# Scores, row sums and projections of a chunked attention with more, narrower matmuls

## The chip, the cores and the metric

The kernel runs as one program on one core of a Trainium2 chip. The metric is the device time of one launch in microseconds (us). Every matmul here is in fp32; in the profile each fp32 matmul stands as two weight loads and two matmul records (a transpose as one of each), so "8 matmuls" of the program are 16 records.

## What is computed

For 4096 tokens of 128 channels (2 batches of 2048) the reference normalises each token and adds two branches to the input. The shapes that matter, in short:

```python
xn = layernorm(x)
# attention within chunks of 64 tokens, 16 heads of 8 channels
q, k, v = split(xn @ w_attn.T); q, k = rope(q), rope(k)
p = softmax(q @ k.T / sqrt(8))            # per chunk and head: 64 x 64
attn = (p @ v) @ w_proj.T
# mixture of 8 experts, two chosen for each token
ffn = sum(w_e * (gelu(xn @ W1_e + b1_e) @ W2_e + b2_e) for e in top2(xn @ gate_w + gate_b))
out = x + attn + ffn
```

## The kernel before

Tokens are worked on in 32 tiles of 128 (two chunks each). The order is written out by hand: `everything` steps n from -2 to 35, and in each step four parts; each engine's block calls its own `attention(n, part)` and `experts(k)` from the same loop, so all engines see one order, and semaphores join them. In step n the attention works on several tiles at once: scores of tile n-1 (parts 0 and 1), transposes of the probabilities of tile n-2 (part 2), weighted sums of tile n-3 and the output projection of tile n-4 (part 3). All 71 expert slots (128 token rows of one expert each) run in one block after the attention of step 20, between its parts; a few rotary (rope) steps and projections of late token pairs are spread among them. So there are three long stretches: attention steps up to 20, the experts, attention steps from 21 on.

On TensorE, whose lines the change touches, one tile of attention is:

- `project` (L386 to L391): queries and keys of a pair of tiles: two matmuls (one for each of q and k), 128x128 weights, 256 token columns each, into PSUM tile `qk_ps`. VectorE reads it for the rope.
- `scores` (L438 to L448): heads are split as 4 groups (g, 32 partitions each) times 4 masks (j): ScalarE has written four copies of the keys, `km`, each with all but one head of every group zeroed. For a group g and a chunk c, one matmul with 64 columns of rotated queries as weights (32 partitions) takes all four masks as 256 moving columns. Groups 0 and 2 go first, then, behind a semaphore of the first half's own last matmul (`s_half`), groups 1 and 3. Eight matmuls fill `s_ps`, 128 x 1024.
- L477: eight transposes of the 128x1024 probabilities into `t_ps`.
- L495: sixteen matmuls with 32 weight columns and 64 moving columns for the weighted values, and L501: eight with 32 weight columns (of ones) and 128 moving columns, for the sums of the softmax. Both rotate over the four column groups of `y_ps`.
- L508: the output projection; L458: the values of a later tile.

VectorE takes the row maximum of `s_ps` (L883), subtracts it into `probs` (L887, `sub_done`), later inverts the sums (L895), adds a finished tile to `acc` (L899) and scales (L905). `s_ps` has one buffer, so `scores` of the next tile waits for `sub_done`, and the next maximum waits for `s_done` of those scores:

```python
wait_from(pe, sub_done, n - 1)
scores(n - 1, (0, 2)).then_inc(s_half, 1)
...
dve.wait_ge(s_done, n)
dve.tensor_reduce(mx[:, :], s_ps[:, :, :], AX.X, ALU.max).then_inc(max_done, 1)
```

Of the kernel before, what the change touches and what calls it, by code (L numbers as in the profile page):

```python
# [26 lines left out]
P = 128  # L27
# [3 lines left out]
HEADS, CHUNK = 16, 64  # L31
HD = C // HEADS
NJ, NG = 4, 4
GRP = NJ * HD
# [24 lines left out]
K_SUM = K_START + SLOT_TILES  # L59
# [32 lines left out]
def build(nc, x, w_attn, w_proj, gate_w, gate_b, w1, b1, w2, b2, consts, out):  # L92
    with ExitStack() as ctx:
        def sb(name, shape, dt=F32):
            return ctx.enter_context(nc.sbuf_tensor("sb_" + name, shape, dt))
# [8 lines left out]
        kc = sb("consts", [P, K_ALL])  # L104
        acc = sb("acc", [P, TILES, C])
        xn = sb("xn", [P, TILES, ROW])
        xnT = sb("xnT", [P, TOKENS])
        wall = sb("expert_weights", [P, E, W_ALL])
        wqk = sb("wqk", [P, 2, P])
# [47 lines left out]
        km = sb("km", [P, 2, NJ, 2 * P])  # L157
# [4 lines left out]
        pT = sb("probsT", [P, 2, NJ * 2, P])  # L162
# [15 lines left out]
        qk_ps = ctx.enter_context(nc.psum_tensor("qk_ps", [P, 4, P], F32))  # L178
        qk2_ps = qk_ps[:, :, :].rearrange("p (s u) c -> p s (u c)", s=2)
        v_ps = ctx.enter_context(nc.psum_tensor("v_ps", [P, 4, P], F32))  # L180
        s_ps = ctx.enter_context(nc.psum_tensor("s_ps", [P, NJ * NG, CHUNK], F32))
        t_ps = ctx.enter_context(nc.psum_tensor("t_ps", [P, 8, P], F32))
        y_ps = ctx.enter_context(nc.psum_tensor("y_ps", [P, 4, P], F32))
# [57 lines left out]
        def wait_from(eng, semaphore, value):  # L241

            if value > 0:
                eng.wait_ge(semaphore, value)

        def rot_of(pair):

            return rot[:, pair % 2, :, :] if pair < LATE_PAIR else rot_late[:, pair - LATE_PAIR, :, :]
# [134 lines left out]
        def _(pe):  # L383
            ident = kc[:, K_ID:K_ID + P]

            def project(pair):  # L386

                wait_from(pe, prod_done, pair)
                for s in range(2):
                    mm = pe.matmul(qk2_ps[:, s, :], wqk[:, s, :], xnT[:, 2 * pair * P:2 * (pair + 1) * P], start=True, stop=True)  # L390
                mm.then_inc(qk_done, 1)  # L391

            pe.wait_ge(consts_in, 16)
# [3 lines left out]
            for g in range(TILES // 4 + 1):  # L397
                if g < TILES // 4:
                    if 4 * g < BY_DVE:
                        pe.wait_ge(xn_ready, 4 * g + 4)  # L400
                    else:
                        pe.wait_ge(last_xn_ready, 4 * g + 4 - BY_DVE)

                    wait_from(pe, xnT_ready, g - 1)
                    for u in range(4):
                        mm = pe.transpose(t_ps[:, 4 * (g % 2) + u, :], xn[:, 4 * g + u, 0:C], ident)
                    mm.then_inc(xnT_done, 1)
                if g >= 1:
                    pe.wait_ge(xnT_ready, g)
                    for u in range(4):  # L410
                        t = 4 * (g - 1) + u
                        mm = pe.matmul(lg_ps[:, t * E:t * E + P], xnT[:, t * P:(t + 1) * P], wgate[:, :],  # L412
                                       start=True, stop=True)
                    mm.then_inc(lg_done, 1)
                if g == 3:

                    pe.wait_ge(wraw_in, 48)
                    for s in range(4):
                        pe.transpose(s_ps[:, 2 * s:2 * s + 2, :], raw[:, s, :], ident)
                    pe.transpose(m_ps[:, 0, 0:E * FC], raw[0:E * FC, 4, :], kc[0:E * FC, K_ID:K_ID + E * FC]).then_inc(wT_done, 1)  # L420
                if g == 6:

                    pe.wait_ge(wT_copied, WT_COPIES)
                    project(0)
# [13 lines left out]
            def scores(m, groups):  # L438

                here = P * (m % 2)  # L440
                for g in groups:
                    gs = slice(GRP * g, GRP * (g + 1))
                    for c in range(2):
                        cs = slice(CHUNK * c, CHUNK * (c + 1))
                        ks = slice(here + CHUNK * c, here + CHUNK * (c + 1))
                        mm = pe.matmul(s_ps[cs, NJ * g:NJ * (g + 1), :], rot_of(m // 2)[gs, 0, ks], km[gs, m // 2 % 2, :, ks],  # L446
                                       start=True, stop=True)
                return mm  # L448

            def attention(n, part, has):  # L450
                if part == 0:
                    if has(2):

                        wait_from(pe, vbd_ready, n - 2)
                        if n == EXPERTS_BEHIND + 1:

                            pe.wait_ge(xsT_ready, SLOT_TILES)
                        pe.matmul(v_ps[:, 0, :], xnT[:, (n - 2) * P:(n - 1) * P], wv[:, :], start=True, stop=True).then_inc(v_done, 1)  # L458
                    if has(1):

                        pe.wait_ge(km_ready, 2 * ((n - 1) // 2) + 2)
                        wait_from(pe, sub_done, n - 1)
                        scores(n - 1, (0, 2)).then_inc(s_half, 1)
                if part == 1:
                    if has(1):

                        pe.wait_ge(s_half, n)
                        scores(n - 1, (1, 3)).then_inc(s_done, 1)
                if part == 2 and has(2):

                    pe.wait_ge(sub_done, n - 1)
                    wait_from(pe, pT_ready, n - 2)
                    if n == EXPERTS_BEHIND + 1:

                        pe.wait_ge(hT_ready, SLOT_TILES)
                    for s in range(8):
                        mm = pe.transpose(t_ps[:, s, :], pr[:, n % 2, 2 * s:2 * s + 2, :].rearrange("p h k -> p (h k)"), ident)  # L477
                    mm.then_inc(t_done, 1)
                if part == 3:
                    if has(3):  # L480

                        a = (n - 3) % 2
                        pe.wait_ge(pT_ready, n - 2)
                        pe.wait_ge(vbd_ready, n - 2)
                        wait_from(pe, yT_ready, n - 3)
                        if n == EXPERTS_BEHIND + 1:

                            pe.wait_ge(biased, SLOT_TILES)
                        vbd_a = vbd[:, a, :, :].rearrange("p q w -> p (q w)")
                        for c in range(2):  # L490
                            cs = slice(CHUNK * c, CHUNK * (c + 1))
                            for i in range(2):
                                for g in range(NG):
                                    first = (PAIRS * c + 2 * g + i) * GRP - i * GRP // 2
                                    pe.matmul(y_ps[GRP * g:GRP * (g + 1), 0, cs], vbd_a[:, first:first + GRP],  # L495
                                              pT[:, a, 2 * g + i, cs], start=(i == 0), stop=(i == 1))

                        for i in range(2):
                            for g in range(NG):
                                first = K_SUM + (1 - i) * GRP // 2  # L500
                                mm = pe.matmul(y_ps[GRP * g:GRP * (g + 1), 1, :], kc[:, first:first + GRP],  # L501
                                               pT[:, a, 2 * g + i, :], start=(i == 0), stop=(i == 1))
                        mm.then_inc(y_done, 1)
                    if has(4):

                        pe.wait_ge(yT_ready, n - 3)
                        wait_from(pe, acc_done, n - 4)
                        pe.matmul(m_ps[:, 0, :], yT[:, n % 2, :], wp[:, :], start=True, stop=True).then_inc(o_done, 1)  # L508
                    if n % 2 == 1 and (n + 3) // 2 < LATE_PAIR:

                        project((n + 3) // 2)

            def experts(n, has):
# [35 lines left out]
                if stage == 0 and LATE_PAIR <= pair < TILES // 2:  # L549
                    project(pair)  # L550
            everything(attention, experts, route_counts)


# [447 lines left out]
```

## Time and profile before

| what | value |
|---|---|
| three runs, us | 347.39, 346.25, 347.83 (median 347.39) |
| the profiled execution, us | 346.65 |
| its span, first to last instruction, us | 344.9 |
| mean granted TensorE clock, share of full | 0.952 |
| TensorE matmul records busy | 302.0 us, 88%, 3808 records |
| TensorE weight loads busy | 249.7 us, 72% |
| VectorE busy | 274.6 us, 80% |
| ScalarE busy | 202.5 us, 59% |
| GpSimd busy | 177.0 us, 51% |

The 1.75 us between the span and the execution's own time lie outside the program's instructions. Busy shares are means over stretches with different limits. Matmul records overlap on TensorE, so a busy matmul row does not say that the array is full; what limits a stretch is read from who waits for whom in it.

### The profile page before, as it was taken

What the parts mean: (1) busy time and instruction counts of PE and PEld (TensorE: products, weight loads), DVE (VectorE), ACT (ScalarE), POOL (GpSimd) and SP (SyncE); (2) the same over time, 40 slices, a digit from 0 to 9 for tenths busy, and PEclk for the clock granted to TensorE, in tenths of its full rate; (3) what the DMA queues carried; (4) which work ended last, traced back from release to release, by engine and by line L of the source; (5) the groups of instructions that cost most, each with busy time, mean ns of one, the idle gap of its engine ahead of it and who ended that gap; (6) DMA issues with size and microseconds to landing.
All of it is one profiled execution on the core that took longest, in us unless ns stands there. A gap on an engine that the chain in (4) does not pass through costs nothing.

```text
span 344.9 us, 10243 instructions
## 1 busy us (share of the span) xinstructions
PE 302.0 (88%) x3808; PEld 249.7 (72%) x3808; DVE 274.6 (80%) x585; ACT 202.5 (59%) x620; POOL 177.0 (51%) x169
## 2 busy tenths in 40 slices
PE   0893779988988898899999999999999999999970
PEld 0772337656655665799999999999999986666650
DVE  5869899999999999966867768759666648888860
ACT  3842224555445655576776776767777786666430
POOL 2610007777777775055756756665566650923120
PEclk9998557999999999999999999999999999999995
DMA  7999995111111111412222221231221008932010
GB/s 214 251 166 182 185 322 155 57 48 56 50 56 55 51 56 53 114 39 67 62 68 66 80 69 56 59 83 52 72 71 51 29 27 208 294 115 64 4 48 15
DMA packets 47489, 32.48 MB, mean 94 GB/s; under 512 B 3738, under 2 KB 44221, under 8 KB 47440
## 3 DMA queue, kind: packets, MB, share of 16 engines
q1 hardware_dynamic: 43120, 23.36, 30.8%
q0 software_dynamic: 4320, 8.47, 7.5%
q8 instruction: 31, 0.51, 0.7%
q14 instruction: 18, 0.15, 0.2%
HBM read 16.47 MB, written 15.80 MB: 94 GB/s over the span
## 4 chain that ended last, share of the span: by engine, by line
PE 70%; DVE 19%; issue 5%; DMA 1%; ACT 1%; DVEq 0%; POOL 0%; SPq 0%; POOLq 0%
PE y_ps L545 18%; PE t_ps L536 18%; PE s_ps L446 9%; PE t_ps L477 6%; PE y_ps L495 4%; DVE sb_mx L883 4%; DVE sb_probs L887 3%; PE y_ps L501 3%; DVE sb_rsum L895 3%; PE m_ps L508 3%; PE v_ps L528 2%; DVE sb_rope_products L680 2%; PE qk_ps L390 2%; PE y_ps L412 2%; DVE sb_rope_products L676 2%
## 5 line engine op out<-in xcount | busy, mean ns | idle before, releaser
L368 POOL DMA_INDIRECT token_results<-sb_ys,sb_xs x71 | 85.8, 1208 | 63.7 <-ACT sb_ys L639 50.8
L632 ACT ACTIVATE sb_hT<-t_ps,sb_wl 128x128 f32<-128x128 f32 x284 | 81.2, 369 | 38.5 <-PE t_ps L536 37.1
L347 POOL DMA_INDIRECT slot_rows<-sb_xn,sb_pos x64 | 62.2, 972 | 51.6 <-DVE sb_late L836 31.5
L536 PE MATMUL t_ps<-sb_xsT,sb_wl 128*128 128x128 f32 x568 | 75.1, 275 | 0.0
L545 PE MATMUL y_ps<-sb_wl,sb_hT 128*128 128x128 f32 x568 | 75.1, 275 | 0.0
L914 DVE COPY sb_wl<-sb_expert_weights 128x1156 f32 x71 | 54.6, 769 | 20.8 <-issue 20.8
L545 PEld LDWEIGHTS y_ps<-sb_wl,sb_hT 128*128 128x128 f32 x568 | 69.1, 192 | 0.4 <-issue 0.4
L536 PEld LDWEIGHTS t_ps<-sb_xsT,sb_wl 128*128 128x128 f32 x568 | 69.0, 192 | 0.3
L613 ACT ACTIVATE sb_probsT<-t_ps 128x1024 f32<-128x1024 f32 x32 | 32.8, 1025 | 54.4 <-PE t_ps L477 54.1
L446 PE MATMUL s_ps<-sb_km,sb_rot 32*64 32x256 f32 x384 | 34.5, 430 | 11.9 <-DVE sb_probs L887 9.3
L883 DVE TENSOR_REDUCE sb_mx<-s_ps 128x16 f32<-128x1024 f32 x32 | 39.0, 1219 | 5.0 <-PE s_ps L446 4.8
L887 DVE TENSOR_TENSOR sb_probs<-s_ps,sb_mx 128x1024 f32<-128x1024 f32 x32 | 39.2, 1224 | 1.1
L477 PEld LDWEIGHTS t_ps<-sb_consts,sb_probs 128*128 128x128 f32 x256 | 28.8, 146 | 12.8 <-issue 12.7
L477 PE MATMUL t_ps<-sb_consts,sb_probs 128*128 128x128 f32 x256 | 36.7, 289 | 0.0
L936 DVE TENSOR_TENSOR sb_ys<-y_ps,sb_wl 128x128 f32<-128x128 f32 x71 | 20.7, 291 | 18.3 <-PE y_ps L545 15.4
L608 ACT COPY sb_vbd<-v_ps 64x64 f32<-64x64 f32 x128 | 26.4, 206 | 11.2 <-PE v_ps L458 10.1
L895 DVE RECIPROCAL sb_rsum<-y_ps 128x128 f32<-128x128 f32 x32 | 30.3, 948 | 2.7 <-PE y_ps L501 2.6
L446 PEld LDWEIGHTS s_ps<-sb_km,sb_rot 32*64 32x64 f32 x384 | 11.1, 138 | 28.0 <-issue 14.3
L592 ACT ACTIVATE sb_km<-sb_rot,sb_consts 128x256 f32<-128x256 f32 x48 | 20.3, 496 | 16.7 <-DVE sb_rot L867 16.7
L639 ACT ACTIVATE sb_ys<-sb_ys,sb_xs 128x128 f32<-128x128 f32 x71 | 29.4, 415 | 0.0
L379 POOL TENSOR_TENSOR sb_acc<-sb_acc,sb_expert_weights 128x1024 f32<-128x1024 f32 (+2 forms) x6 | 9.8, 1637 | 26.4 <-DVE sb_acc L899 26.2
L495 PE MATMUL y_ps<-sb_probsT,sb_vbd 128*32 128x64 f32 x1024 | 21.4, 225 | 1.3 <-DVE sb_yT L905 1.3
(101 smaller groups left out, 365.7 us busy)
## 6 DMA issues: line engine op xcount, KB each, us to landing
slot_rows<-sb_zeros SPq DMA_DIRECT2D x1, 4680.0 KB, 32.8
sb_xs<-slot_rows SPq DMA_DIRECT2D x36, 130.0 KB, 2.3
sb_expert_weights<-in_L_ffn_w SPq DMA_DIRECT2D x1, 2048.0 KB, 36.6
sb_expert_weights<-in_L_ffn_w SPq DMA_DIRECT2D x8, 256.0 KB, 5.7
sb_xn<-token_results SPq DMA_DIRECT2D x3, 512.0 KB, 7.4
sb_expert_weights<-token_results SPq DMA_DIRECT2D x3, 512.0 KB, 7.5
out<-sb_acc SPq DMA_DIRECT2D x3, 512.0 KB, 5.0
sb_acc<-in_L_attn_x SPq DMA_DIRECT2D x3, 384.0 KB, 5.8
```

The costliest lines, as they stand in the source:

```text
L347: pool.indirect_dma_start(xg_dram, bass.IndirectOffsetOnAxis(ap=pos[:, k, t:t + 1], axis=0), xn[:, t, :], None).then_inc(scattered[h], 16)
L368: pool.indirect_dma_start(y_dram, bass.IndirectOffsetOnAxis(ap=xs[:, u, ICOL:ROW].bitcast(I32), axis=0), ys[:, w, :], None, bounds_check=T ...
L446: mm = pe.matmul(s_ps[cs, NJ * g:NJ * (g + 1), :], rot_of(m // 2)[gs, 0, ks], km[gs, m // 2 % 2, :, ks], start=True, stop=True)
L477: mm = pe.transpose(t_ps[:, s, :], pr[:, n % 2, 2 * s:2 * s + 2, :].rearrange("p h k -> p (h k)"), ident)
L495: pe.matmul(y_ps[GRP * g:GRP * (g + 1), 0, cs], vbd_a[:, first:first + GRP], pT[:, a, 2 * g + i, cs], start=(i == 0), stop=(i == 1))
L536: mm = pe.matmul(t_ps[:, FC * (m % 2) + f, :], wl[:, m % RING, f * P:(f + 1) * P], xsT[:, m % 2, :], start=True, stop=True)
L545: mm = pe.matmul(y_ps[:, 2, :], hT[:, m % 2, f, :], wl[:, m % RING, W_2 + f * C:W_2 + (f + 1) * C], start=(f == 0), stop=(f == FC - 1))
L632: ins = act.activation(hT[:, m % 2, f, :], t_ps[:, FC * (m % 2) + f, :], ACT.Gelu, bias=wl[:, m % RING, W_B1 + f:W_B1 + f + 1])
L883: dve.tensor_reduce(mx[:, :], s_ps[:, :, :], AX.X, ALU.max).then_inc(max_done, 1)
L887: dve.tensor_tensor(pr[:, (n - 1) % 2, :, :], s_ps[:, :, :], mx[:, :].rearrange("p (h a) -> p h a", a=1).to_broadcast([P, NJ * NG, CHUNK]) ...
L895: dve.reciprocal(rsum[:, :], y_ps[:, 1, :]).then_inc(rsum_done, 1)
L914: dve.tensor_copy(wl[:, m % RING:m % RING + 1, :], wall[:, bass.ds(e, 1), :]).then_inc(wl_ready, 1)
```

## The change

The same products are cut into narrower matmuls. `scores` takes one mask at a time: 64 moving columns instead of 256, four times as many matmuls, each with its own load of the same weights; the masks are the outer loop, so that within a half the four combinations of two groups and two chunks still follow each other. The sums (L501) take one chunk at a time: 64 moving columns, twice as many matmuls. `project` takes one tile at a time: 128 columns, twice as many matmuls. Waits and semaphore counts stay as they are; each increment moves to the last of the narrower matmuls.

```diff
--- before.py
+++ after.py
@@ -387,7 +387,9 @@
 
                 wait_from(pe, prod_done, pair)
                 for s in range(2):
-                    mm = pe.matmul(qk2_ps[:, s, :], wqk[:, s, :], xnT[:, 2 * pair * P:2 * (pair + 1) * P], start=True, stop=True)
+                    for t in range(2):
+                        mm = pe.matmul(qk_ps[:, 2 * s + t, :], wqk[:, s, :], xnT[:, (2 * pair + t) * P:(2 * pair + t + 1) * P],
+                                       start=True, stop=True)
                 mm.then_inc(qk_done, 1)
 
             pe.wait_ge(consts_in, 16)
@@ -438,13 +440,14 @@
             def scores(m, groups):
 
                 here = P * (m % 2)
-                for g in groups:
-                    gs = slice(GRP * g, GRP * (g + 1))
-                    for c in range(2):
-                        cs = slice(CHUNK * c, CHUNK * (c + 1))
-                        ks = slice(here + CHUNK * c, here + CHUNK * (c + 1))
-                        mm = pe.matmul(s_ps[cs, NJ * g:NJ * (g + 1), :], rot_of(m // 2)[gs, 0, ks], km[gs, m // 2 % 2, :, ks],
-                                       start=True, stop=True)
+                for j in range(NJ):
+                    for g in groups:
+                        gs = slice(GRP * g, GRP * (g + 1))
+                        for c in range(2):
+                            cs = slice(CHUNK * c, CHUNK * (c + 1))
+                            ks = slice(here + CHUNK * c, here + CHUNK * (c + 1))
+                            mm = pe.matmul(s_ps[cs, NJ * g + j, :], rot_of(m // 2)[gs, 0, ks], km[gs, m // 2 % 2, j, ks],
+                                           start=True, stop=True)
                 return mm
 
             def attention(n, part, has):
@@ -495,11 +498,13 @@
                                     pe.matmul(y_ps[GRP * g:GRP * (g + 1), 0, cs], vbd_a[:, first:first + GRP],
                                               pT[:, a, 2 * g + i, cs], start=(i == 0), stop=(i == 1))
 
-                        for i in range(2):
-                            for g in range(NG):
-                                first = K_SUM + (1 - i) * GRP // 2
-                                mm = pe.matmul(y_ps[GRP * g:GRP * (g + 1), 1, :], kc[:, first:first + GRP],
-                                               pT[:, a, 2 * g + i, :], start=(i == 0), stop=(i == 1))
+                        for c in range(2):
+                            cs = slice(CHUNK * c, CHUNK * (c + 1))
+                            for i in range(2):
+                                for g in range(NG):
+                                    first = K_SUM + (1 - i) * GRP // 2
+                                    mm = pe.matmul(y_ps[GRP * g:GRP * (g + 1), 1, cs], kc[:, first:first + GRP],
+                                                   pT[:, a, 2 * g + i, cs], start=(i == 0), stop=(i == 1))
                         mm.then_inc(y_done, 1)
                     if has(4):
 
```

TensorE's order in a step of the first attention stretch, from the output projection to the next values, with the waits: before

```order
L390 MATMUL qk_ps<-sb_xnT,sb_wqk 128x256 [waits prod_done]
L390 MATMUL qk_ps<-sb_xnT,sb_wqk 128x256
L458 MATMUL v_ps<-sb_wv,sb_xnT 128x128 [waits vbd_ready]
L446 MATMUL s_ps<-sb_km,sb_rot 64x256 [waits sub_done,km_ready]
L446 MATMUL s_ps<-sb_km,sb_rot 64x256 x3
L446 MATMUL s_ps<-sb_km,sb_rot 64x256 [waits s_half]
L446 MATMUL s_ps<-sb_km,sb_rot 64x256 x3
L477 MATMUL t_ps<-sb_consts,sb_probs 128x128 [waits pT_ready,sub_done]
```

and with the change (its lines are numbered one to five higher):

```order
L391 MATMUL qk_ps<-sb_xnT,sb_wqk 128x128 [waits prod_done]
L391 MATMUL qk_ps<-sb_xnT,sb_wqk 128x128 x3
L461 MATMUL v_ps<-sb_wv,sb_xnT 128x128 [waits vbd_ready]
L449 MATMUL s_ps<-sb_km,sb_rot 64x64 [waits sub_done,km_ready]
L449 MATMUL s_ps<-sb_km,sb_rot 64x64 x15
L449 MATMUL s_ps<-sb_km,sb_rot 64x64 [waits s_half]
L449 MATMUL s_ps<-sb_km,sb_rot 64x64 x15
L480 MATMUL t_ps<-sb_consts,sb_probs 128x128 [waits pT_ready,sub_done]
```

Nothing has moved past anything; between the same waits stand 4 projections instead of 2, and 16 score matmuls instead of 4 in each half.

One tile of the last attention stretch on TensorE, before

```order
L446 MATMUL s_ps<-sb_km,sb_rot_late 64x256 x8
L477 MATMUL t_ps<-sb_consts,sb_probs 128x128 x8
L495 MATMUL y_ps<-sb_probsT,sb_vbd 32x64 x16
L501 MATMUL y_ps<-sb_probsT,sb_consts 32x128 x8
L508 MATMUL m_ps<-sb_wp,sb_yT 128x128
```

and with the change:

```order
L449 MATMUL s_ps<-sb_km,sb_rot_late 64x64 x32
L480 MATMUL t_ps<-sb_consts,sb_probs 128x128 x8
L498 MATMUL y_ps<-sb_probsT,sb_vbd 32x64 x16
L506 MATMUL y_ps<-sb_probsT,sb_consts 32x64 x16
L513 MATMUL m_ps<-sb_wp,sb_yT 128x128
```

The sums (L506) now have the shape of the weighted values ahead of them (L498); the other lines keep theirs.

## Rows read from the trace of the kernel before

**Rows 1.** The page: busy time of two engines; granted TensorE clock in 40 slices.
```profile
PE 302.0 (88%) x3808; PEld 249.7 (72%) x3808; DVE 274.6 (80%) x585; ACT 202.5 (59%) x620; POOL 177.0 (51%) x169
...
PEclk9998557999999999999999999999999999999995
```

**Rows 2.** Busy time by stretch: stretch, length, PE, PEld, DVE, ACT, POOL, clock, DMA share, GB/s.
```profile
41.00:60.60 19.60, 15.31 (x177) 9.74 (x178) 18.88 (x31) 8.37 (x23) 7.09 (x8) 0.63 0.83 247
...
60.60:141.00 80.40, 72.05 (x1255) 49.04 (x1255) 79.12 (x125) 43.12 (x114) 56.32 (x61) 1.00 0.20 61
...
141.00:280.00 139.00, 138.18 (x1225) 136.91 (x1224) 97.92 (x236) 101.62 (x354) 82.85 (x68) 1.00 0.22 60
...
284.20:325.10 40.90, 40.01 (x762) 26.35 (x762) 36.47 (x51) 25.24 (x69) 14.89 (x8) 1.00 0.55 144
```

**Rows 3.** Timeline of the last attention stretch: start us, length us, engine, line [idle before].
```profile
299.15 1.22 DVE L887 TENSOR_TENSOR sb_probs<-s_ps,sb_mx 128x1024 f32<-128x1024 f32 x1
300.52 1.40 PE L446 MATMUL s_ps<-sb_km,sb_rot_late 32*64 32x256 f32 x16
301.98 1.23 DVE L883 TENSOR_REDUCE sb_mx<-s_ps 128x16 f32<-128x1024 f32 x1 [0.41 <-PE s_ps L446]
303.24 1.22 DVE L887 TENSOR_TENSOR sb_probs<-s_ps,sb_mx 128x1024 f32<-128x1024 f32 x1
304.61 1.40 PE L446 MATMUL s_ps<-sb_km,sb_rot_late 32*64 32x256 f32 x16
```

**Rows 4.** The chain that ended last: start us, us, what; first and last full scores.
```profile
284.13 0.69 PE s_ps L446 x8
...
325.09 0.69 PE s_ps L446 x8
```

**Rows 5.** Timeline of the first attention stretch, VectorE and TensorE.
```profile
105.43 1.40 PE L446 MATMUL s_ps<-sb_km,sb_rot 32*64 32x256 f32 x16
107.60 1.22 DVE L883 TENSOR_REDUCE sb_mx<-s_ps 128x16 f32<-128x1024 f32 x1
110.22 1.40 PE L446 MATMUL s_ps<-sb_km,sb_rot 32*64 32x256 f32 x16 [0.71 <-DVE sb_probs L887]
112.63 1.22 DVE L883 TENSOR_REDUCE sb_mx<-s_ps 128x16 f32<-128x1024 f32 x1
```

**Rows 6.** One half of the scores: first round of four, all; record lengths (min/median/max ns).
```profile
301.25 0.45 PE L446 MATMUL s_ps<-sb_km,sb_rot_late 32*64 32x256 f32 x4
301.25 0.66 PE s_ps L446 x8
L446 PE MATMUL s_ps<-sb_km,sb_rot_late x114: 374/396/426, 296.4 to 325.1; 32*64 32x256 f32 x114
```

**Rows 7.** Trains at full clock: L495 (first round, all), L501, L536 (chain), L390; lengths.
```profile
302.87 0.26 PE L495 MATMUL y_ps<-sb_probsT,sb_vbd 128*32 128x64 f32 x4
302.87 0.65 PE L495 MATMUL y_ps<-sb_probsT,sb_vbd 128*32 128x64 f32 x32
303.34 0.62 PE L501 MATMUL y_ps<-sb_probsT,sb_consts 128*32 128x128 f32 x16
144.89 0.89 PE t_ps L536 x8
230.63 1.03 PE L390 MATMUL qk_ps<-sb_xnT,sb_wqk 128*128 128x256 f32 x4
L495 PE MATMUL y_ps<-sb_probsT,sb_vbd x1024: 216/219/317, 53.9 to 333.4; 128*32 128x64 f32 x171
L501 PE MATMUL y_ps<-sb_probsT,sb_consts x512: 272/273/421, 54.7 to 333.8; 128*32 128x128 f32 x171
```

**Rows 8.** TensorE at the lower clock, and the first scores behind it.
```profile
49.71 2.34 PE L446 MATMUL s_ps<-sb_km,sb_rot 32*64 32x256 f32 x16 [1.51 <-DVE sb_probs L887]
57.02 1.41 PE L446 MATMUL s_ps<-sb_km,sb_rot 32*64 32x256 f32 x16
```

**Rows 9.** DMA queues: packets, MB, share of 16 engines.
```profile
q8 instruction: 31, 0.51, 0.7%
```

## The prediction

> **What bounds the kernel now.** I read the busy times first: TensorE and VectorE are both near the top, and TensorE's clock is at its lower level only early on [rows 1]. That names no limit, so I cut the span into stretches [rows 2]. From 60.6 to 141 us VectorE is busy 79.12 of 80.40 us; from 284.2 to 325.1 us VectorE has gaps (36.47 of 40.90) while TensorE shows work nearly always. The timeline tells what ends last in each.
>
> In the last stretch it is a loop over one buffer, `s_ps` [rows 3]. The subtraction ends at 299.15 + 1.22 = 300.37, the scores start at 300.52 and last 1.40, the maximum starts at 301.98 (VectorE had idled 0.41 us for L446), the next subtraction at 303.24, the next scores at 304.61. One round is 304.61 - 300.52 = 4.09 us: 1.40 scores, about 0.06 signal, 1.23 + 1.22 on VectorE with 0.03 between, 0.15 signal. Whatever the scores gain or lose is gained or lost by every tile. The chain holds 11 such tiles, from 284.13 to 325.09 [rows 4].
>
> In the first stretch the same loop has room [rows 5]. Scores end at 105.43 + 1.40 = 106.83; VectorE, busy with sums and rope, takes the next maximum only at 107.60: 0.77 us spare, 0.70 after the signal. The next ones end at 111.62, maximum at 112.63: 0.94 spare. TensorE itself stands idle 0.71 us once in such a pair of tiles. So here VectorE bounds, and longer scores are free up to about 0.35 us a tile (two tiles against 0.71).
>
> **The change part by part.** *Scores.* Within a half the records come in rounds of four (two groups by two chunks), which run beside each other. The first round of a half takes 0.45 us and the whole half, two rounds, 0.66: a round of 256 columns costs 0.21 [rows 6]. A half now has 8 rounds of 64 columns. The first round's end comes earlier by what a shorter record saves, 0.374 - 0.219 = 0.155 [rows 6, 7], so at 0.295; each further round adds p. The half takes 0.295 + 7p, and all hangs on p, which no row shows for this shape (32 rows, 64 weight columns, 64 moving):
> - lower end: the streaming alone, 0.21 / 4 = 0.053: 0.67 us, +0.01 a half. A gain is excluded, since the moving columns are the same in number and already run four abreast.
> - nearest row: L495, 32 weight and 64 moving columns, also four abreast: (0.65 - 0.26) / 7 = 0.056 [rows 7], 0.69 us, +0.03.
> - its weight load is half as wide. Where weights are as wide as the moving columns, one record follows the other at 0.89 / 8 = 0.111 (L536, 128 and 128), against (0.62 - 0.273 - 0.02) / 3 = 0.109 for L501 with narrow weights (0.02 being the stagger of the four in a round). A round of 64-column loads takes 0.45 - 0.374 - 0.02 = 0.056 [rows 6], as long as the streaming, so I add that 0.002.
> - upper end: load and stream in turn, 0.056 + 0.053 = 0.109: 1.06 us, +0.40 a half.
>
> I take p = 0.058, nearest to L495: 0.70 us, **+0.04 a half, 0.08 a tile**. In the last stretch 11 x 0.08 = 0.9 us. In the first stretch 0.08 is far below 0.35: nothing, its cover being VectorE's sums and rope; without that cover its 16 tiles (80.40 us at 112.63 - 107.60 = 5.03) would add 16 x 0.08 = 1.3 us.
>
> Here the Trainium skill speaks against the change. "TensorE: Matmul & The Clock Gate", Part 3, under what overlaps, says that a weight load overlaps running matmuls only if it goes to another row group; by that rule p would be the upper end. L495 disagrees in this trace: its loads use all 128 rows, as do the matmuls that run, and its rounds still follow at 0.056. The same page (the section that asks why it is 56 ns and not 53.3) puts a floor of about 25 ns under the distance of two matmuls however short; by it a half of 32 records would take 31 x 0.025 + 0.27 = 1.05 us. L495 disagrees again: its 32 records in 0.65 us, the last 0.22 long, stand 14 ns apart.
>
> *Sums (L501).* 16 records of 128 columns now take the shape of L495: 7 x 0.056 + 0.24 = 0.63 us against 0.62 [rows 7]. In the last stretch they stand on TensorE beside the loop; TensorE has next to no gaps there (40.01 of 40.90 us) [rows 2], so I count the 0.01: 14 tiles with the tail, 0.1 us.
>
> *Projections (L390).* Four records of 256 columns take 1.03 us; eight of 128 take 7 x 0.111 + 0.273 = 1.05 [rows 7]. Four pairs lie among the experts, where TensorE is busy 138.18 of 139.00 us [rows 2]: 4 x 0.02 = 0.1 us. The others lie under VectorE.
>
> *Cold start.* At the lower clock streaming is twice as long while the loads are hidden below it, so the narrower form is relatively dearer by less; the scores of 2.34 us [rows 8] lengthen by less than the 0.08 above, on one tile of the path: nothing.
>
> *Instructions.* TensorE's records rise from 3808 to 5920. They are fetched: 31 packets, 0.51 MB [rows 9], 16 KB each; in proportion 17 more. Each took 0.7% of 16 engines' 344.9 us / 31 = 1.2 us, and one would be needed every 4 us instead of 7 in the attention. I count them as hidden, as those of today are.
>
> **Sum:** 0.9 + 0.1 + 0.1 = +1.1 us. The profiled execution took 346.65, so 347.75 by it; it lies 0.74 below the median of the three runs. I set the sum on the middle of all four, 347.0: **348.1 us**. A measurement of this kernel tells about 0.5%, 1.7 us, from no change; this is less.
>
> **The rivals.**
> 1. *Slower: loads and matmuls of this shape take turns.* p = 0.109. For it: the four abreast share their 32 rows in twos, and no long train of this shape exists before. Against: L495. Price: 0.80 a tile, 11 x 0.80 = 8.8 in the last stretch; in the first, TensorE becomes the bound: 2 x 0.80 + 0.03 a pair, less 0.71 of room, is 0.92, eight pairs, 7.4; with the 0.2 of sums and projections 347.0 + 16.4, some 363 us. It decides from p = 0.065 on: there 2 x 0.09 x 11 is 2 us. (It is what the skill's overlap rule above would bring; its floor comes to nearly the same.) Chance 0.09, with milder forms (p of 0.065 to 0.08, 349 to 352 us) another 0.05.
> 2. *Slower: instruction fetch.* TensorE takes in nearly twice the instructions per tile (140 matmul records for 76, with as many loads); if 11 packets in the last stretch each held it for the 1.2 us of a fetch, 11 x 1.2 + 1.1 = 14 us more, 361. Against: no such holes now, where L495 and L501 already run as densely. Chance 0.05.
> 3. *Slower: the clock rises later.* It stood at the lower level (0.5, 1.2 GHz) until some point between 50 and 57 us [rows 1, 8]. One more cold tile costs 57.02 - 49.71 = 7.3 us against the 5.0 of a later one [rows 5]: +2.3 on the sum, 350.4 us. No row ties the rise to the shape of the matmuls. Chance 0.06.
> 4. *Faster: the clock rises earlier, or the rounds pack better.* VectorE is busy 18.88 of the 19.60 us in which it could help [rows 2], so at most 0.7 us: 347.4, still no change; faster by over 0.5% needs the machine's drift. Chance 0.05.
>
> **How the numbers follow.** My forecast keeps 0.70. Slower by over 0.5%: rivals 1 to 3, 0.25. Faster: 0.05. The range starts at the fastest run plus the lower end of the costs (346.25 + 22 x 0.01 + 0.2, 346.7) and reaches to the slowest run plus the sum and one cold tile (347.83 + 1.1 + 2.3 = 351.2); what is left out above is rivals 1 and 2, some 0.14, below some 0.04.
>
> **What would show it.** Right: score rows of 64 columns, 32 in a half of about 0.70 us; the round of the last stretch 4.17 instead of 4.09 us; maxima of the first stretch as far apart as now (5.03 us); sums at 0.63; projections at 1.05. Wrong: a half of 1 us or more (rival 1); holes on both PE rows that no semaphore ends, about as many as packets (rival 2); lower clock beyond 57 us (rival 3); or VectorE gaps before its maxima in the first stretch.

## The result, and the profile after

| | us |
|---|---|
| before, median of 6 runs | 347.07 (346.18 to 347.83) |
| the change, median of 6 runs | 358.86 (356.29 to 362.89) |
| ratio | 1.0322, 95% interval 1.0271 to 1.0373 |
| the profiled execution of the change | 356.58, its span 354.7, mean granted clock 0.951 |

By the medians the change makes the kernel 11.8 us slower. The ratio is that of the means without the slowest run of the change (362.89), which fell in a slower state of the chip: 3.2%, 11.2 us. The forecast was 348.1 us, with 346.7 to 351.2 as its range. The profiled execution is among the fastest of the six, so the traces account for 354.7 - 344.9 = 9.8 us, and not for all of 11.8.

From the page of the change: busy time of the two TensorE rows and VectorE; the granted clock in 40 slices; the queue that brings instructions; the row maximum, with the idle time before it in the last column.

```profile
PE 309.6 (87%) x5920; PEld 284.4 (80%) x5920; DVE 275.8 (78%) x585; ACT 202.8 (57%) x620; POOL 176.7 (50%) x169
...
PEclk9998557999999999999999999999999998999995
...
q8 instruction: 47, 0.77, 1.0%
...
L888 DVE TENSOR_REDUCE sb_mx<-s_ps 128x16 f32<-128x1024 f32 x32 | 39.0, 1220 | 11.4 <-PE s_ps L449 11.4
```

Against [rows 1, 9] VectorE does the same work and 16 more instruction packets come. Its maxima wait 11.4 us for scores, 4.8 on the page of before. One slice late in the span has a clock below full, which no slice there had.

The timeline of TensorE's matmuls in the last stretch, the counterpart of [rows 3] (start us, length us, engine, line, operation, count, idle before and what ended it):

```profile
290.81 1.47 PE L449 MATMUL s_ps<-sb_km,sb_rot 32*64 32x64 f32 x64
292.20 1.09 PE L480 MATMUL t_ps<-sb_consts,sb_probs 128*128 128x128 f32 x8
293.22 0.66 PE L498 MATMUL y_ps<-sb_probsT,sb_vbd 128*32 128x64 f32 x32
293.69 0.63 PE L506 MATMUL y_ps<-sb_probsT,sb_consts 128*32 128x64 f32 x32
...
294.97 1.04 PE L449 MATMUL s_ps<-sb_km,sb_rot 32*64 32x64 f32 x33
297.55 0.69 PE L449 MATMUL s_ps<-sb_km,sb_rot 32*64 32x64 f32 x31 [1.55 <-issue]
298.18 1.09 PE L480 MATMUL t_ps<-sb_consts,sb_probs 128*128 128x128 f32 x8
299.20 0.95 PE L498 MATMUL y_ps<-sb_probsT,sb_vbd 128*32 128x64 f32 x32
299.90 1.10 PE L506 MATMUL y_ps<-sb_probsT,sb_consts 128*32 128x64 f32 x32
...
302.08 2.13 PE L449 MATMUL s_ps<-sb_km,sb_rot_late 32*64 32x64 f32 x62
```

The first tile is the forecast come true: scores 1.47 long, and one round of 294.97 - 290.81 = 4.16 us (4.17 predicted). In the next tile TensorE stops after 33 of 64 records, inside one half of the scores, where nothing is waited for: "issue" means that no semaphore ended the 1.55 us. After it TensorE runs slowly: the sums take 1.10 instead of 0.63, the next scores 2.13. That round is 302.08 - 294.97 = 7.11 us.

The chain that ended last has such pieces on it in other places too (start us, us, what):

```profile
296.00 1.55 issue
...
310.28 0.43 PE y_ps L506 x28
310.71 0.27 issue
310.98 0.31 PE y_ps L506 x4
...
318.64 0.58 PE y_ps L498 x32
319.23 0.43 issue
319.66 0.66 PE y_ps L506 x32
...
323.38 0.45 PE y_ps L498 x18
323.84 1.44 issue
325.27 0.37 PE y_ps L498 x11
...
335.14 0.70 PE s_ps L449 x32
```

They fall in the scores, the values and the sums alike, once after 18 records of 32, once after 28 of 32: at no fixed place of the program's work. What they have in common is the count. Busy time and instructions from the start to inside three of the holes (stretch, length, PE, PEld, DVE, ACT, POOL, clock, DMA share, GB/s):

```profile
0.00:310.80 310.80, 279.14 (x4930) 259.01 (x4930) 249.07 (x545) 186.79 (x577) 169.16 (x162) 0.96 0.42 102
0.00:319.30 319.30, 287.20 (x5182) 265.69 (x5182) 256.02 (x555) 191.56 (x591) 171.42 (x163) 0.96 0.41 99
0.00:324.50 324.50, 291.29 (x5308) 269.03 (x5308) 260.22 (x560) 193.86 (x597) 172.66 (x164) 0.96 0.41 99
```

Between the second and the third hole TensorE issues (5308 - 5182) matmuls and as many loads, 252; between the first and the second twice that, 504. Counting every record of TensorE's queue in the trace, waits too, it is 256 and 512. The change has 12198 TensorE instructions, 47.6 times 256, and 47 packets of 16 KB came: a packet holds 256 instructions. From 283 us to the last scores every "issue" piece of over 0.2 us on that chain stands where the issued count leaves 193 modulo 256. Over the whole run 13 holes of over 0.25 us stand there (from one start to the next), 9.2 us together. (The count starts at the first recorded instruction, so that 193 marks the boundary only up to a constant.) The next table is worked out from those counts and from the instruction queue's own transfers; I call a packet open from such a count on. Its columns: where the packet ahead opens, how long after that the fetch starts, how long it takes, how long the packet ahead lasts, the hole, and the time from landing to the new packet's first instruction.

```
packet ahead  fetch starts  fetch    packet ahead  hole   landing to
opens at us   after us      took us  lasts us      us     first use us
 85.73          1.78         0.92      4.73        none     (ready in time)
287.83          1.19         1.31      3.97        none     (ready in time)
291.80          3.21         1.20      3.94        1.81     1.34
297.55          2.79         1.20      5.12        0.34     1.47
315.05          1.99         1.27      3.96        0.65     1.35
319.66          2.89         1.25      3.96        1.66     1.48
```

The fetches of the table start 1.2 to 3.2 us after the packet ahead opened and take about 1.2 us, and behind a hole some 1.4 us have gone by from landing to first instruction. Of the 13 holes only the two longest are of packets that had not landed when they were wanted; at the other eleven the packet had landed 0.6 to 1.2 us before TensorE stopped. Before, a packet lasted 6.7 us in the last stretch (median) and the shortest margin between landing and need was 1.85 us. Now it lasts 3.96 us, less than a packet needs whose fetch starts late (3.21 + 1.20 + 1.34 = 5.75 at the longest hole).

**Account of the 9.8 us.** The first whole scores of the last stretch start at 286.64 instead of 284.13 [rows 4]: +2.51, of which 0.51 stood before the first scores of all. The last ones start at 335.11 (335.14 on the chain) instead of 325.09: the ten rounds gained 48.47 - 40.96 = 7.51. The tail is 0.2 shorter. Of the 7.51, ten rounds at 4.162 instead of 4.096 make 0.66; the holes of those rounds over 0.2 us (1.81, 0.34, 0.20, 0.49, 0.65, 1.66) make 5.15; most of the other 1.7 lies in the two rounds at lowered clock. Here are three stretches in the same columns:

```profile
299.00:303.00 4.00, 3.96 (x90) 3.23 (x88) 3.05 (x5) 1.80 (x5) 3.92 (x3) 0.57 1.05 283
303.00:335.00 32.00, 29.29 (x961) 24.51 (x961) 24.68 (x33) 16.71 (x44) 6.77 (x4) 1.00 0.23 66
290.80:294.97 4.17, 4.09 (x142) 3.46 (x141) 3.66 (x6) 2.46 (x7) 0.04 (x1) 1.00 1.18 303
```

The granted clock is mostly at its lower level (0.5, 1.2 GHz) from 299 to 303 us, which begins 1.4 us after the longest hole ended, and full (2.4 GHz) in the other two stretches.

### The profile page after: what moved, and what is told of

Its sections match the earlier page's. It is cut to its first block, busy times and chain, and to the rows that moved or that the text cites. A ratio compares the mean times of both kernels' runs of the same rounds, so it can differ in the third digit from the quotient of the medians.

```text
span 354.7 us, 14467 instructions
## 1 busy us (share of the span) xinstructions
PE 309.6 (87%) x5920; PEld 284.4 (80%) x5920; DVE 275.8 (78%) x585; ACT 202.8 (57%) x620; POOL 176.7 (50%) x169
## 4 chain that ended last, share of the span: by engine, by line
PE 77%; DVE 12%; issue 5%; DMA 1%; ACT 1%; DVEq 0%; POOL 0%; SPq 0%; POOLq 0%
PE y_ps L550 18%; PE t_ps L541 18%; PE s_ps L449 11%; PE t_ps L480 8%; PE y_ps L498 5%; PE y_ps L506 4%; PE m_ps L513 3%; PE qk_ps L391 3%; PE v_ps L533 2%; DVE sb_mx L888 2%; PE y_ps L414 2%; PE v_ps L461 2%; DVE sb_probs L892 1%; DMA sb_acc<-in_L_attn_x 1%; DVE sb_rsum L900 1%
## 5 line engine op out<-in xcount | busy, mean ns | idle before, releaser
L888 DVE TENSOR_REDUCE sb_mx<-s_ps 128x16 f32<-128x1024 f32 x32 | 39.0, 1220 | 11.4 <-PE s_ps L449 11.4
L449 PE MATMUL s_ps<-sb_km,sb_rot 32*64 32x64 f32 x1536 | 36.8, 235 | 9.5 <-DVE sb_probs L892 5.5
L449 PEld LDWEIGHTS s_ps<-sb_km,sb_rot 32*64 32x64 f32 x1536 | 29.8, 143 | 17.2 <-issue 9.4
L498 PE MATMUL y_ps<-sb_probsT,sb_vbd 128*32 128x64 f32 x1024 | 22.8, 227 | 3.8 <-issue 2.4
```

What stands on the lines that cost most here:

```text
L449: mm = pe.matmul(s_ps[cs, NJ * g + j, :], rot_of(m // 2)[gs, 0, ks], km[gs, m // 2 % 2, j, ks], start=True, stop=True)
```

## The experiments

F is the theory that TensorE runs out of instructions; its rival W is that the narrow score matmuls themselves cost the time. Program sizes, in instructions of TensorE: before 7974, the change 12198 (the traces record 8 fewer of each).

**Narrow scores alone** (before, with the change's edit of `scores` only; 11046 instructions).

```diff
+                for j in range(NJ):
...
-                        mm = pe.matmul(s_ps[cs, NJ * g:NJ * (g + 1), :], rot_of(m // 2)[gs, 0, ks], km[gs, m // 2 % 2, :, ks],
+                            mm = pe.matmul(s_ps[cs, NJ * g + j, :], rot_of(m // 2)[gs, 0, ks], km[gs, m // 2 % 2, j, ks],
```

> Only the scores are narrow; sums and projections as before. TensorE's program has 11046 instructions (7974 before, 12198 with the whole change). Theory F (TensorE runs dry: a packet of 256 instructions must last longer than the fetch of the next, which in the trace of the change starts 0 to 3.7 us after the last one opens, takes 1.2 and is usable some 1.4 us after it has landed): a packet lasts about 4.3 us in the last stretch, against 3.9 in the change and 6.8 before, so fewer and shorter holes, +4 to +8 us (351 to 355). Theory W (narrow scores cost by themselves, by their own shape, beyond the 0.07 us a tile seen in undisturbed tiles): nearly the whole 11.8 us, 357 to 359.

353.65 us, ratio 1.0167 (1.012 to 1.0215). In the profiled execution (357.63) a packet lasts 4.2 us and rounds of 4.16 follow each other. One fetch starts 3.3 us after the packet ahead opened, and there stands the one hole. The timeline of matmuls, then the clock (columns as above):

```profile
295.45 1.27 PE L447 MATMUL s_ps<-sb_km,sb_rot 32*64 32x64 f32 x49
298.24 0.70 PE L447 MATMUL s_ps<-sb_km,sb_rot 32*64 32x64 f32 x15 [1.51 <-issue]
298.87 1.97 PE L478 MATMUL t_ps<-sb_consts,sb_probs 128*128 128x128 f32 x8
...
303.78 2.35 PE L447 MATMUL s_ps<-sb_km,sb_rot_late 32*64 32x64 f32 x64
```

```profile
298.24:312.00 13.76, 13.64 (x231) 11.14 (x231) 7.50 (x10) 5.29 (x14) 7.94 (x4) 0.51 0.77 212
312.00:335.00 23.00, 22.50 (x694) 18.60 (x698) 19.60 (x27) 12.60 (x34) 3.52 (x2) 1.00 0.09 27
```

The hole is 1.73 us by the instructions' starts. The rounds that start at 295.45, 303.78 and 310.98 take 8.33, 7.20 and 4.47 us: 20.00 - 3 x 4.16 - 1.73 = 5.8 us more went in the 13.76 us at 0.51 of the clock. So in this execution the slow stretch behind one late packet cost more than the hole itself. By the medians about half the change's loss comes with the scores alone.

**Sums and projections alone** (the other two edits; 9126 instructions).

```diff
+                    for t in range(2):
+                        mm = pe.matmul(qk_ps[:, 2 * s + t, :], wqk[:, s, :], xnT[:, (2 * pair + t) * P:(2 * pair + t + 1) * P],
...
+                        for c in range(2):
+                            cs = slice(CHUNK * c, CHUNK * (c + 1))
```

> Only sums and projections are narrow, scores wide. 9126 instructions on TensorE. Theory F: a packet lasts about 5.7 us in the last stretch, longer than nearly every fetch; at most one hole: 347 to 348.5. Theory W: the same, 347 to 348.

347.51 us of 10 runs, ratio 1.0013 (0.9989 to 1.0037): no cost that the runs can tell, no hole over 0.25 us; a packet lasts 5.4 us in the last stretch. So these two edits cost nothing by themselves, yet on top of the scores they bring 353.65 to 358.86: the parts do not add up, as a limit of supply would have it.

**Wide scores, values and sums by 32 columns** (13094 instructions).

```diff
-                        for c in range(2):
-                            cs = slice(CHUNK * c, CHUNK * (c + 1))
+                        for h in range(4):
+                            c, cs = h // 2, slice(32 * h, 32 * (h + 1))
...
-                                mm = pe.matmul(y_ps[GRP * g:GRP * (g + 1), 1, :], kc[:, first:first + GRP],
-                                               pT[:, a, 2 * g + i, :], start=(i == 0), stop=(i == 1))
+                                    mm = pe.matmul(y_ps[GRP * g:GRP * (g + 1), 1, cs], kc[:, first:first + GRP],
+                                                   pT[:, a, 2 * g + i, cs], start=(i == 0), stop=(i == 1))
```

> Scores and projections stay wide as before; weighted values and sums are cut to 32 moving columns instead (32 + 32 matmuls a tile), so that TensorE's program has 13094 instructions, more than the change, with no narrow score. Theory F: a packet lasts some 3.5 us in the attention, holes as in the change or more, +10 to +20 us (357 to 367), each hole at the end of a packet, 193 issued instructions into one. Theory W: no narrow score, no cost but the longer sums themselves (16 rounds of 0.03 to 0.036 us instead of 8 of 0.056, some 0.1 us a tile): 347.5 to 349.

379.27 us, ratio 1.0941 (1.0861 to 1.1022): above what either theory expected, so that F's number was missed too; W falls, since the scores are as before. At 193 modulo 256 stand 19 holes over 0.25 us, which sum to 24.7 of the 31.7 us by which the median rose; the other 7 us were not split. The timeline of its weight loads:

```profile
302.69 0.55 PEld L503 LDWEIGHTS y_ps<-sb_probsT,sb_consts 128*32 128x32 f32 x53
306.33 0.20 PEld L503 LDWEIGHTS y_ps<-sb_probsT,sb_consts 128*32 128x32 f32 x10 [3.09 <-issue]
```

I had reckoned with packets of even length. But values and sums now leave in one dense burst, so that a packet of the attention lasts between 1.1 and 6.4 us, and a short one leaves its successor no time, however punctual that is.

**Scores by two masks at a time** (128 columns; 8998 instructions).

```diff
-                for j in range(NJ):
+                for j in range(0, NJ, 2):
...
-                            mm = pe.matmul(s_ps[cs, NJ * g + j, :], rot_of(m // 2)[gs, 0, ks], km[gs, m // 2 % 2, j, ks],
+                            mm = pe.matmul(s_ps[cs, NJ * g + j:NJ * g + j + 2, :], rot_of(m // 2)[gs, 0, ks], km[gs, m // 2 % 2, j:j + 2, ks],
```

> The kernel before with its scores by two masks at a time (128 moving columns, 16 matmuls a tile instead of 8), sums and projections as before: TensorE's program has 8998 instructions, 7974 before, 11046 with scores by one mask alone. If the time goes where TensorE runs out of instructions, the cost has a threshold: a packet of 256 now lasts about 5.9 us in the attention (half the way in count from before to the narrow sums, which cost nothing), its successor is usable in time, there is no hole over 0.5 us at a packet's end, and the time is within 1 us of before (347 to 348.5). If narrower score matmuls cost by their number (a rule of TensorE's own, or of the buffer s_ps), 8 more a tile are a third of the 24 of scores_only, and the time is a third of its 6 us above before, 349 to 350, spread over all tiles.

347.51 us of 10 runs, ratio 1.0014 (0.9996 to 1.0032). The loss has a threshold, not a price by the matmul. Two successive rounds of it:

```profile
298.84 1.41 PE L447 MATMUL s_ps<-sb_km,sb_rot_late 32*64 32x128 f32 x32
...
302.95 1.30 PE L447 MATMUL s_ps<-sb_km,sb_rot_late 32*64 32x128 f32 x28
```

The round is 4.11 us. A fetch started 3.25 us late here as well (at 292.61), but its packet was wanted only 6.1 us after the one ahead opened, 1.71 us after landing, and there is no hole.

**Small result loads.** What stands ahead of a late fetch? In the change the loads of expert results (L308) are under way from 290 to 300 us, when the DMA engines move some 290 KB in each us. This kernel is the change with each of these loads cut to its first tile, so that most expert results are left out of the output.

```diff
-                    sp.dma_start(got[k][:, ts, :], y_t[k][:, ts, :]).then_inc(got_in[g], 16)
+                    sp.dma_start(got[k][:, ts.start:ts.start + 1, :], y_t[k][:, ts.start:ts.start + 1, :]).then_inc(got_in[g], 16)
```

> The whole change, but the expert results of each token group are fetched for its first tile alone (1/8 to 1/2 of the bytes), so the output lacks most of them; this takes 3.5 MB of DMA out of the last stretch, where the change's two long holes lie. If the late start of a fetch (3.2 us in the 1.8 us hole at 295.7) comes from these transfers: the holes up to 311 us shrink to 0.6 us at most and the clock does not fall behind them, 353 to 356. If the fetch is late whatever else moves: 357 to 360, holes as in the change.

353.43 us, ratio 1.0182 (1.0137 to 1.0227), 5.4 us less than the change. The hole of 1.81 us is gone: the fetch there starts 1.17 us after the packet ahead opened instead of 3.21, and the weight loads of the scores, where it stood, run in rounds of 4.16 (first pair of rows). The only hole over 0.7 us comes later (second pair):

```profile
292.61 0.58 PEld L449 LDWEIGHTS s_ps<-sb_km,sb_rot 32*64 32x64 f32 x32 [0.16 <-issue]
...
296.77 0.66 PEld L449 LDWEIGHTS s_ps<-sb_km,sb_rot_late 32*64 32x64 f32 x32 [0.16 <-issue]
...
316.86 0.36 PEld L498 LDWEIGHTS y_ps<-sb_probsT,sb_vbd 128*32 128x32 f32 x18 [0.17 <-issue]
318.83 0.21 PEld L498 LDWEIGHTS y_ps<-sb_probsT,sb_vbd 128*32 128x32 f32 x11 [1.61 <-issue]
```

Its packet's fetch started 3.08 us after the packet ahead opened, and just behind a 512 KB store of finished rows that ran from 314.2 to 316.3 us.

**Small loads and late stores.** The same, with the stores of finished rows held back to the end (most expert results left out again); one run, without an interval.

```diff
-                sp.wait_ge(tile_done, g + 1)
+                sp.wait_ge(tile_done, len(GROUPS) - 1)
```

> The change with the small loads of small_loads and, besides, the output stores held back until the last group is done, so that nothing but instruction packets moves in most of the last stretch (the output lacks most expert results; the tail grows by the stores, 6 to 9 us). If the late fetch at 313 to 316 us of small_loads waited for the store of 512 KB that ran just then: it starts 0.6 to 2 us after the packet before it opens, like the others, and the hole of 1.67 us behind it falls below 0.6. If fetches are late at that place for another reason: the hole stays over 1.4.

At the same place of the program, 18 loads into L498:

```profile
319.29 0.36 PEld L498 LDWEIGHTS y_ps<-sb_probsT,sb_vbd 128*32 128x32 f32 x18 [0.17 <-issue]
320.05 0.21 PEld L498 LDWEIGHTS y_ps<-sb_probsT,sb_vbd 128*32 128x32 f32 x11 [0.40 <-issue]
```

The fetch started 1.88 us after the packet ahead opened, and the hole is 0.46 us by the starts (1.67 before); no hole of the last stretch is over 0.5. Its time, 353.76, is one run and carries the stores at the end. That bulk transfers delay fetches is shown at both places; that some lag of 1 to 2 us stays without them is shown too.

**The maximum taken twice**, in before and in the change: every tile is slower by one VectorE maximum, into a spare tile.

```diff
...
+                    dve.tensor_reduce(mx_spare[:, :], s_ps[:, :, :], AX.X, ALU.max).then_inc(spare_done, 1)
+                    dve.wait_ge(spare_done, n)
```

> The kernel before with the row maximum taken twice (once into a spare tile), which slows every tile by about 1.3 us and leaves TensorE's program as it is. Serves as the base of the next run. Both theories: some 32 x 1.3 = 42 us more, 385 to 392.

> The whole change with the row maximum taken twice: TensorE uses its instructions as many as in the change, but a fifth to a quarter more slowly (a packet lasts about 5.2 us in the last stretch). Theory F: nearly all fetches are in time; against before_two_max only the 0.07 us a tile of the last stretch and a hole or two are left: +0.5 to +3 us. If what the change costs is tied to the number of instructions or matmuls and not to their rate: +8 to +12 us, as without the second maximum.

391.25 and 393.09 us (1.1264 and 1.1311 of before): with TensorE held to a slower pace, the change costs 1.84 us instead of 11.8. Its packets now last 5.2 us, and three holes over 0.25 us are left, 2.3 us together. Both of these kernels also show the lower clock in many slices, so the pair is read by its difference only.

**Shift.** 32 one-off small matmuls (128 instructions, half a packet) in TensorE's wait for the routing: the rest of the program is the same, but all packet boundaries move.

```diff
+                    for _ in range(32):
+                        pe.matmul(v_ps[0:32, 2, 0:8], kc[:, 0:32], kc[:, 0:8], start=True, stop=True)
```

> The whole change with 32 tiny matmuls (128 instructions, half a packet) in the 6 us in which TensorE waits for the routing, so that every packet ends half a packet earlier in the work. Theory F: holes again where 193 instructions of a packet have been issued, hence at other places of the tiles; their sum depends on which fetch meets which transfer: 354 to 361 in all. If holes belong to places in the work (a line, a wait): they stay at the same tiles and lines, and not at 193.

355.29 us, ratio 1.0241 (1.0193 to 1.0289). The holes moved with the count: the long one now stands in the sums, after 6 loads of 32.

```profile
293.37 0.18 PEld L508 LDWEIGHTS y_ps<-sb_probsT,sb_consts 128*32 128x32 f32 x6
294.99 0.47 PEld L508 LDWEIGHTS y_ps<-sb_probsT,sb_consts 128*32 128x32 f32 x26 [1.45 <-issue]
```

At 193 modulo 256 of the new count stand 11 holes over 0.25 us, 5.6 us together, so the cause is the boundary and not the instruction at it. Half a packet more of instructions did not cost more: the median is 3.6 us below that of the change, though the intervals of the two ratios overlap. That the sum of the holes depends on which packets meet the transfers fits this and was not shown by itself.

Together (the profiled executions; packet length as a median and margin in us; the margin runs from a packet's landing to the last instruction of the packet ahead, below zero where it landed too late; holes over 0.25 us):

```
kernel          instr.  packet, last   least    holes     us of
                        stretch        margin             run (median)
before           7974     6.7           1.85    none      347.07
two masks        8998     5.8           1.71    none      347.51
sums, proj.      9126     5.4           1.35    none      347.51
scores alone    11046     4.2          -0.28     1,  1.7  353.65
the change      12198     3.96         -0.48    13,  9.2  358.86
shift           12326     3.95         -0.23    11,  5.6  355.29
32 columns      13094     3.97         -1.75    19, 24.7  379.27
```

What F says of the holes fits every run, though its number for the 32 columns was too low; W fell with the 32 columns. No version here beats the kernel before: the two that keep packets over 5 us long equal it.

## Why the prediction was wrong

- **Scores.** Right. p came out near 0.058: a whole block takes 1.47 us against 1.40, and an undisturbed round 4.16 us, 0.066 more where 0.08 was said. Rival 1 (loads and matmuls in turn) is refuted. On the rule of the Trainium skill that was weighed ("TensorE: Matmul & The Clock Gate", Part 3, what overlaps), the measured rounds decide: loads that go to the same rows as running matmuls did overlap, at the pace of L495. Nor does that page's floor of about 25 ns (the section that asks why it is 56 ns) show: the 32 records of a half take 0.69 us on the chain, the last of them 0.22 long, so they start some 15 ns apart.
- **Sums and projections.** Right: 0.63 us for the sums and 1.06 for the projections on the timeline (1.05 predicted), and 1.0013 for both edits together.
- **First stretch.** Undisturbed tiles cost nothing, as said (a pair of tiles takes 9.80 us, from the transposes at 63.70 to those at 73.50, and 9.82 before); but eight holes of 0.28 to 0.83 us used up the room that VectorE's cover gave, and the maxima were pushed back: some 2 us, the cold tile included. That tile took 57.94 - 50.22 = 7.72 us against 7.31 [rows 8], 0.4 where nothing was said, and all of it lies in the projections (the change, then before):

```profile
56.25 1.53 PE L391 MATMUL qk_ps<-sb_xnT,sb_wqk 128*128 128x128 f32 x8
...
55.74 1.13 PE L390 MATMUL qk_ps<-sb_xnT,sb_wqk 128*128 128x256 f32 x4
```

From 55.70 to 57.00 us the granted clock is still 0.50 in the change and 1.00 before. So rival 3 came by a fraction of a tile, not by a whole one: the scores at 57.94 take 1.53 us, at full clock. The small loads, with the same matmuls, have 1.00 from 55.60 us on, so the later rise need not be the change's doing.

- **Instructions: the step that failed.** "I count them as hidden, as those of today are." The text had the two numbers that speak against it, one packet every 4 us and 1.2 us each, and compared these two alone. What is to be compared with the 4 us is the whole way of a packet: the lag until the fetch starts (1.0 to 3.2 us at the 13 holes), the transfer of 1.2, and 1.4 until it is used. At the 13 holes this took 3.7 to 5.8 us. Before, 6.7 us covered that, with 1.85 us of margin at the least between landing and need; it could be had from the trace of before by its packets, and was not worked out. That the margin was 1.85 and that some 1.4 of it is needed left about 0.45 us, for a step that cut the packet's life by 2.7.
- **Rival 2** was the mechanism, and got 0.05. It priced 11 packets at the 1.2 us of a transfer, 361 us; measured 358.86. The near hit on the time is partly luck: no hole stands at every packet, the 13 are 0.3 to 1.8 us long, eight of them lie in the first stretch, and part of the loss in the last stretch is the lower clock behind one of them, which that rival did not have. The argument against it ("no such holes now, where L495 and L501 already run as densely") took the density of a burst for that of 256 instructions; a packet also covers the slower transposes and waits around it.

The Trainium skill ("Runtime: NRT & Kernel Launch", Instruction fetch mechanics) describes the refill in blocks of 16 KiB, 256 instructions, the next of which is fetched while one runs, and calls the crossing mostly hidden. The trace agrees on the blocks (holes 256 instructions apart). It disagrees on the hiding once a block lasts some 4 us: 13 holes, 9.2 us.

**Open.** What happens in the 1.4 us between landing and first use, and in the 1 to 2 us before a fetch that no bulk transfer delays, no run tells apart. A lowered clock stands behind the longest hole of the change, of the scores alone and of the shift (0.50 from 297.0 to 303.6 us, after 293.49 + 1.50), and with 32 columns behind the holes of 1.85 and 3.17 us; but the hole of 1.66 us at 323.62 in the change and that of 1.67 in the small loads were not followed by it, and kernels with longer VectorE rounds show the lower clock without holes. That a hole lowers the clock was not tried by itself. The 2.3 us between the profiled execution and the median of the change are not in any trace.

## What to carry to other kernels

Count TensorE's instructions per microsecond as a resource of its own: divide the stretch by its packets of 256, and compare with the whole way of a packet, here some 4 us when the DMA engines are quiet and up to 5.8 behind bulk loads or stores, not with the transfer alone. In the trace of the kernel before, look up the least margin between a packet's landing and its need. Here the kernels with 1.35 us or more had no hole over 0.25 us, and those with 0.64 (the late stores) or less did. Where little more than 1.4 us is left, cutting matmuls narrower can cost time even where each train of them is as fast as it was.

## What the runs showed of the hardware that was not expected

- The holes stand 256 instructions apart or a multiple of it, at 193 modulo 256 of the recorded count, in the change, in the shifted kernel and in all others that have them, whatever the instruction at that count is.
- From the landing of a late packet to its first instruction it took 1.07 to 1.61 us, median about 1.4, in seven kernels; a packet that had landed over 1.6 us before its first instruction had no hole over 0.25 us ahead of it.
- A fetch of 16 KB waits behind bulk transfers: its start moved from 3.08 to 1.88 us after the packet ahead opened when a 512 KB store was taken away.
- One hole of 1.73 us was followed by 13.76 us at a mean clock of 0.51, in which another 5.8 us went.
